# Query tiles of 128 and 192 keys, reordered opening transfers and 24 dummy passes in a fused attention and mixture-of-experts layer

### What is the reference?

```python
h = patches @ W + b + pos                        # 16 x 64 x 256
h = concatenate([h, txt], axis=1)                # 16 x 192 x 256
# attention on layernorm(h)
fluct = abs(x[:, -1] - x[:, -2])
scale = sigmoid(a * fluct.mean() + (1 - a) * fluct[0, 0])   # a = sigmoid(alpha)
half = floor(24 + (120 - 24) * scale).astype(int32) // 2
scores = where(abs(i - j) <= half, q @ k.T / sqrt(hd), -1e30)
out = softmax(scores) @ v                        # per head, then W_o, Wfc, bfc
h = h + out
# experts on layernorm(h): top-1 of 8, gelu(x @ W1 + b1) @ W2 + b2, times the gate
h = h + moe(h)
```

### What does the change do?

The tiles of a pair are cut anew. TA holds the ta blocks of both sequences, X0 the image and tb blocks of the first, X1 the tb and image blocks of the second. The four X steps have 128 keys for each head, with different keys for the upper and the lower 64 queries; the two TA steps have 192. At the opening TA, which needs no image rows, goes first; the transfers are in another order, and those of the mask, the biases and the output weights are issued once the text has landed. TensorE opens with 24 dummy matmuls instead of 14.

```diff
-FIRST = [("IMG", 0, 0), ("XT", 0, T0), ("XT", 0, T1), ("K", 0, T0), ("Q", 0, T0), ("K", 0, T1), ("Q", 0, T1),
-         ("XT", 0, TI), ("K", 0, TI), ("V", 0, T0)]
+FIRST = [("IMG", 0, 0), ("XT", 0, TA), ("K", 0, TA), ("V", 0, TA), ("XT", 0, X0), ("K", 0, X0), ("Q", 0, X0),
+         ("XT", 0, X1)]
...
 def halves(k):
-    return 4 if k % 6 < 4 else 2
+    return 2 if k % 6 < 4 else 4
...
+            sp.dma_start(alpha_c, alpha.partition_broadcast(128)).then_inc(last_in, 16)
             sp.dma_start(last2, txt_last).then_inc(last_in, 16)
-            sp.dma_start(alpha_c, alpha.partition_broadcast(128)).then_inc(last_in, 16)
-            for b in range(2):
-                sp.dma_start(h[:, b, :], txt[b]).then_inc(text_in[b], 16)
+            def text_rows(P):
+                for b in range(2):
+                    sp.dma_start(h[64 * b:64 * b + 64, TA, :], txt[2 * P + b, 0:64, :]).then_inc(text_in[TA], 16)
+                sp.dma_start(h[64:128, X0, :], txt[2 * P, 64:128, :]).then_inc(text_in[X0], 16)
+                sp.dma_start(h[0:64, X1, :], txt[2 * P + 1, 64:128, :]).then_inc(text_in[X1], 16)
             sp.dma_start(patch_sb[:, 0, :, :], patches[:, 0, :, :]).then_inc(patch_in[0], 16)
-            sp.dma_start(cst[:, :], const).then_inc(const_in, 16)
+            text_rows(0)
             sp.dma_start(posb_bc[:, :], pos.partition_broadcast(128)).then_inc(pos_in, 16)
             sp.dma_start(btok_bc, b_tok.partition_broadcast(128)).then_inc(pos_in, 16)
+            sp.dma_start(cst[:, :], const).then_inc(const_in, 16)
+            for t in (TA, X0, X1):
+                sp.wait_ge(text_in[t], 32 if t == TA else 16)
             sp.dma_start(dist_sb, dist).then_inc(dist_in, 16)
...
-            for i in range(14):
+            for i in range(24):
                 mm(bank[0][:, :].rearrange("p (a e) -> p a e", a=4), ones_b[:, :], wide_ones, start=True, stop=True)
...
-                lo, n = (0, 384) if t < TI else (384, 256)
+                lo, n = M_AT[t], 256 if t < TA else 384
...
-                if t < TI:
-                    for g in range(4):
-                        r = slice(32 * g, 32 * g + 32)
-                        mm(S[g][:, 0:384], qT[r, m, 128 * t:128 * t + 128], z[r, t, m, :], start=False, stop=True)\
-                            .then_inc(scored, 1)
-                else:
-                    (two heads x four banks x two sequences: 16 matmuls of 64 queries and 128 columns)
+                for g in range(4):
+                    r = slice(32 * g, 32 * g + 32)
+                    for half in range(2):
+                        q = qT[r, m, 128 * t + 64 * half:128 * t + 64 * half + 64]
+                        o = S[g][64 * half:64 * half + 64, 0:n]
+                        if t < TA:
+                            keys = z[r, :, t, m, 64 * half:64 * half + 128]
+                            last = mm(o.rearrange("p (a n) -> p a n", a=2), q, keys, start=False, stop=True)
+                        else:
+                            last = mm(o.rearrange("p (a n) -> p a n", a=2), q, z[r, :, half, m, 0:192], start=False,
+                                      stop=True)
+                    last.then_inc(scored, 1)
...
                 for s in range(2):
                     heads = [(2 * s + i, jj, 32 * (2 * i + jj)) for i in range(2) for jj in range(2)]
-                    if t < TI:
-                        (four matmuls of 128 columns, and four of 64 for the left 64 keys)
-                    else:
-                        (two sequences x four matmuls of 64 columns)
+                    for half in range(2):
+                        o = slice(128 * s + 64 * half, 128 * s + 64 * half + 64)
+                        for g, jj, r in heads:
+                            if t < TA:
+                                b, kind, chunk = t, V_IT if half == t else V_TT, jj
+                            else:
+                                b, kind, chunk = half, V_IT if half == jj else V_TT, 2 * jj
+                            last = mm(ps[r:r + HD + 1, o], v[:, b, kind + jj, 4 * m + g, :],
+                                      probT[:, g, 128 * chunk + 64 * half:128 * chunk + 64 * half + 64], start=True,
+                                      stop=True)
+                        for g, jj, r in heads if t == TA else ():
+                            last = mm(ps[r:r + HD + 1, o], v[:, half, V_LEFT_ODD if jj else V_LEFT_EVEN, 4 * m + g, :],
+                                      probT[:, g, 128 + 64 * half:192 + 64 * half], start=False, stop=True,
+                                      skip_group_check=True)
...
-                drained_inc(v.tensor_tensor(h[:, TI, :], bank_of(key)[:, 0:D], posb_bc[:, :], ALU.add), key)
+                v.tensor_tensor(h[0:64, X0, :], bank_of(key)[0:64, 0:D], posb_bc[0:64, :], ALU.add)
+                drained_inc(v.tensor_tensor(h[64:128, X1, :], bank_of(key)[64:128, 0:D], posb_bc[64:128, :], ALU.add),
+                            key)
...
-                if t == TI:
-                    for b, lo in ((0, V_LEFT_EVEN), (1, V_IMG_EVEN)):
-                        r = slice(64 * b, 64 * b + 64)
-                        v.tensor_tensor(vb[r, b, lo:lo + 2, :, 0:HD], ps[r, :, :, :], bias[r, :, :, :], ALU.add)
-                else:
-                    v.tensor_tensor(vb[:, t, V_TXT:V_TXT + 2, :, 0:HD], ps, bias, ALU.add)
+                for half in range(2):
+                    r = slice(64 * half, 64 * half + 64)
+                    b, lo = (half, V_TT) if t == TA else (t, V_IT if half == t else V_TT)
+                    v.tensor_tensor(vb[r, b, lo:lo + 2, :, 0:HD], ps[r, :, :, :], bias[r, :, :, :], ALU.add)
```

More of the change, by code:

```diff
@@ L143 @@
 DE = D + E
-V_TXT, V_LEFT_EVEN, V_IMG_ODD, V_IMG_EVEN, V_LEFT_ODD = 0, 2, 3, 4, 5
+V_TT, V_IT, V_LEFT_EVEN, V_LEFT_ODD = 0, 2, 4, 5
+M_AT, M_ALL = (0, 256, 512), 896
 def constants():
@@ L157, in constants @@
     c[:, C_REGION:C_REGION + 8] = REGION * np.arange(8)
-    c[:, C_TOK] = p + IMG - 2 * SEQ
-    c[:, C_TOK + 1] = p + IMG - SEQ
-    c[:, C_TOK + 2] = np.where(p < IMG, p - 2 * SEQ, p - IMG - SEQ)
+    c[:, C_TOK] = np.where(p < 64, p, p + 64) - 2 * SEQ
+    c[:, C_TOK + 1] = np.where(p < 64, p + 128, p - 64) - SEQ
+    c[:, C_TOK + 2] = np.where(p < 64, p + 64 - 2 * SEQ, p - SEQ)
     c[:, C_PAD] = TOK
@@ L176, in distances @@
 def distances():
[L178 to L185, removed]
+    img, ta, tb = np.arange(64), 64 + np.arange(64), 128 + np.arange(64)
+    c = np.zeros((128, M_ALL), np.float32)
+    left, right = np.concatenate([img, ta, tb]), np.concatenate([tb, ta, img])
+    for lo, upper, lower, keys_u, keys_l in ((0, img, tb, left[:128], left[64:]), (256, tb, img, right[:128], right[64:]),
+                                             (512, ta, ta, left, right)):
+        n = 2 * len(keys_u)
+        c[:64, lo:lo + n] = 2 * abs(upper[:, None] - np.tile(keys_u, 2)[None, :])
+        c[64:, lo:lo + n] = 2 * abs(lower[:, None] - np.tile(keys_l, 2)[None, :])
     return c
@@ L377, in fusion_kernel @@
         experts_in = sem("experts_in")
-        text_in = [sem(f"text_in{i}") for i in range(2)]
+        text_in = [sem(f"text_in{i}") for i in range(3)]
         filled = sem("filled")
@@ L498, in place_image_v, with place_a_v @@
+            def place_a_v(P):
                 v = vals[P % 2]
[L499 to L503, removed]
+                await_drained(sp, ("V", P, TA))
+                for b in range(2):
+                    src, dst = slice(64 * b, 64 * b + 64), slice(64 - 64 * b, 128 - 64 * b)
+                    sp.dma_start(v[dst, b, V_IT:V_IT + 2, :, :], v[src, b, V_TT:V_TT + 2, :, :])\
+                        .then_inc(v_placed[b], 16)
@@ L505, in load_text @@
             def load_text(P):
                 sp.wait_ge(xhat_ready, 3 * P)
-                sp.wait_ge(hb_ready, 3 * P - 1)
-                for b in range(2):
-                    sp.dma_start(h[:, b, :], txt[2 * P + b]).then_inc(text_in[b], 16)
+                sp.wait_ge(hb_ready, 3 * P)
+                text_rows(P)
             def rows_to_dram(P, t):
                 sp.wait_ge(xf_ready, ln2_count(P, t))
-                if t == TI:
-                    for b in range(2):
-                        r = (2 * P + b) * SEQ
-                        sp.dma_start(rows_dram[r:r + IMG, :], hx[64 * b:64 * b + 64, t, :]).then_inc(rows_out[t], 16)
-                else:
-                    r = (2 * P + t) * SEQ + IMG
-                    sp.dma_start(rows_dram[r:r + TXT, :], hx[:, t, :]).then_inc(rows_out[t], 16)
+                for half in range(2):
+                    r = ((2 * P, 2 * P) if t == X0 else (2 * P + 1, 2 * P + 1) if t == X1 else (2 * P, 2 * P + 1))[half] * SEQ
+                    r += ((0, 128) if t == X0 else (128, 0) if t == X1 else (64, 64))[half]
+                    sp.dma_start(rows_dram[r:r + 64, :], hx[64 * half:64 * half + 64, t, :]).then_inc(rows_out[t], 16)
@@ L613, in _ @@
                 sp.wait_ge(scattered[r], 16 * ((SLOT_TILES - r + 1) // 2))
```

(85 more changed lines are left out.)

164 lines of the change are left out of this document (75 added, 89 removed).

### What did one profiled run look like?

One profiled execution on the slowest core, in us unless ns is written; L12 is line 12 of the kernel. 1 busy time (PEld: TensorE's weight loads), 2 busy tenths in 40 slices (PEclk: granted clock), 3 DMA queues, 4 the chain that ended last, 5 costly groups with the idle time before them and its releaser, 6 DMA issues.

```text
span 566.8 us, 16453 instructions
## 1 busy us (share of the span) xinstructions
PE 530.2 (94%) x6071; PEld 444.4 (78%) x6072; DVE 304.0 (54%) x907; ACT 261.3 (46%) x842; POOL 211.5 (37%) x299
## 2 busy tenths in 40 slices
PE   6989999999999999998999899999999999999992
PEld 3767778678677676785867698889999999999981
DVE  4666787977978878879888636211111111111110
ACT  1356575564755755646656744243222333223330
POOL 5640254452642734616444236422222222222211
PEclk8989999999999999999999999999999999999997
DMA  7381311323123113331157321785555556555100
GB/s 252 112 324 43 108 45 28 103 43 96 53 45 110 41 29 104 44 110 40 26 172 254 140 94 39 248 319 188 197 197 204 202 197 204 197 193 205 60 12 0
DMA packets 28048, 71.99 MB, mean 127 GB/s; under 512 B 9599, under 2 KB 15744, under 8 KB 22738
## 3 DMA queue, kind: packets, MB, share of 16 engines
q1 hardware_dynamic: 22274, 58.24, 31.4%
q0 software_dynamic: 4736, 11.31, 6.6%
q10 hardware_dynamic: 976, 1.58, 0.9%
HBM read 59.22 MB, written 10.59 MB: 123 GB/s over the span
## 4 chain that ended last, share of the span: by engine, by line
PE 75%; DVE 13%; ACT 5%; issue 2%; DMA 1%; POOL 1%; SPq 0%; DVEq 0%; POOLq 0%
PE bank L864 19%; PE bank L879 19%; PE bank L663 6%; PE bank L773 5%; PE bank L649 4%; PE bank L668 3%; ACT prob L966 3%; PE bank L749 3%; DVE nmax L1171 3%; PE bank L796 3%; PE bank L701 3%; PE bank L741 2%; DMA w_sb<-in_patches 1%; PE bank L778 1%; PE bank L800 1%
## 5 line engine op out<-in xcount | busy, mean ns | idle before, releaser
L966 ACT ACTIVATE prob<-bank,nmax 128x192 f32<-128x192 f32 (+1 forms) x384 | 130.2, 429 | 85.1 <-DVE nmax L1171 85.1
L1040 ACT ACTIVATE hidT<-bank,w_sb 128x128 f32<-128x128 f32 x248 | 70.7, 368 | 150.1 <-PE bank L864 146.2
L864 PEld LDWEIGHTS bank<-tokT,w_sb 128*128 128x128 f32 x992 | 115.6, 192 | 3.7 <-issue 2.2
L864 PE MATMUL bank<-tokT,w_sb 128*128 128x128 f32 x992 | 116.3, 275 | 1.8 <-DVE probT L1180 1.1
L879 PE MATMUL bank<-w_sb,hidT 128*128 x496 | 112.8, 380 | 2.8 <-DVE y_sb L1406 2.8
L879 PEld LDWEIGHTS bank<-w_sb,hidT 128*128 128x128 f32 x496 | 91.7, 190 | 14.8 <-issue 3.7
L1171 DVE TENSOR_REDUCE nmax<-bank 128x2 f32<-128x384 f32 (+1 forms) x192 | 84.8, 504 | 20.9 <-PE bank L749 17.1
L1567 POOL DMA_INDIRECT out<-y_sb,tmeta x31 | 31.1, 1004 | 140.5 <-DVE y_sb L1406 137.3
L773 PE MATMUL bank<-cst,prob 128*128 128x128 f32 x384 | 57.8, 283 | 4.1 <-ACT probT L973 3.1
L1313 DVE COPY tokT<-bank 128x256 f32<-128x256 f32 x29 | 12.3, 424 | 87.0 <-PE bank L829 86.9
L773 PEld LDWEIGHTS bank<-cst,prob 128*128 128x128 f32 x384 | 42.4, 141 | 16.2 <-ACT probT L973 5.7
(11 more groups left out here) (200 smaller groups left out, 704.7 us busy)
## 6 DMA issues: line engine op xcount, KB each, us to landing
w_sb<-in_w SPq DMA_DIRECT2D x31, 1028.0 KB, 4.6
w_sb<-in_w SPq DMA_DIRECT2D x8, 1024.0 KB, 5.0
rows_scratch<-hx SPq DMA_DIRECT2D x16, 256.0 KB, 2.3
w_sb<-in_patches SPq DMA_DIRECT2D x1, 2304.0 KB, 8.1
h<-in_txt SPq DMA_DIRECT2D x16, 128.0 KB, 5.6
rows_scratch<-hx SPq DMA_DIRECT2D x16, 128.0 KB, 2.4
b_bc<-in_b SPq DMA_DIRECT2D x1, 1024.0 KB, 10.4
w_sb<-in_w_tok ACTq DMA_DIRECT2D x2, 384.0 KB, 4.6
```

Source lines behind the costliest of these rows:

```text
L864: last = mm(up_ps[r][n][:, 128 * (f % 4):128 * (f % 4) + 128], w1_sb[:, c, k * FF + 128 * f:k * FF + 128 * f + 128], tokT[:, r, k, :], sta ...
L966: last = a_(prob[:, k % 2, g, c], S[g][:, c], ACT.Exp, bias=nmax[:, g, i:i + 1])
L1040: last = a_(hidT[:, r, f, :], up_ps[r][n][:, 128 * (f % 4):128 * (f % 4) + 128], ACT.Gelu, bias=w1_sb[:, c, 2 * FF + f:2 * FF + f + 1])
```

### How long did it take before?

| | before |
|---|---|
| time, median of 3 runs | 567.9 us (566.61 to 569.32) |
| profiled execution | 568.92 us |
| its span | 566.8 us |
| TensorE matmul busy | 530.2 us (94%) |
| VectorE busy | 304.0 us (54%) |
| ScalarE busy | 261.3 us (46%) |
| GpSimd busy | 211.5 us (37%) |
| mean granted TensorE clock | 0.984 |
| share of TensorE in the chain that ended last | 75% |

### Faster or slower?

The kernel needs nearly the same time, 0.42% less.

| | before | after |
|---|---|---|
| median | 568.68 us (20 runs, 565.0 to 572.25) | 566.05 us (20 runs, 562.31 to 569.84) |
| ratio | 1 | 0.9958 [0.9939, 0.9977] |
| profiled execution | 568.92 us | 564.1 us |
| its span | 566.8 us | 562.2 us |

What follows compares the result with a forecast made beforehand. TensorE, busy for 94% of the span, was taken to bound the kernel. From 567.9 us, 13 came off in the pairs and 3 at the opening, and the last step added 0.5: 552.4 us, range 544 to 561.

Steps and rivals of the forecast that it cites:

- the sum: Whole kernel: 567.9 less 13 us in the pairs, less 3 at the opening, plus 0.5 for the last step, 552.4 us.
- ten more dummy passes and earlier patches: Opening: they fill most of 4.2 us of idling before the image product; scores about 4 us earlier, 3 net.
- eight turns of the probabilities: Each pair: 8 of 64 turns removed at 0.151 us each, 1.2 us of TensorE time.
- counted 1.6 as kept: Eight pairs: of 2.0 us a pair, 16 in all, 13 kept, as VectorE and ScalarE lose work too.
- the step with 192 keys for each head: TA step of a pair: scores at 0.95 us, near the image step it replaces (0.43 for half its scores).
- the times of the new scores: Scores in the pairs: an X step at 0.70 us, a TA step at 0.95; four X steps save 0.9 us.
- the way to a slower kernel that the forecast named: Scores' halves do not overlap in fp32: 1.9 us a pair more against 1.1 saved, near 574 us; slower: 0.04.
- the cost of the last step: End of the eighth pair: the longer last step gives back 0.5 us; the experts stay as they are.

### Why was the prediction wrong?

The prediction was 552.4 us against 567.9; the kernel took 566.05 against 568.68, a ratio of 0.9958 [0.9939, 0.9977]. The direction was right and the size was not: 2.6 us came of 15.5. The two profiled executions are 4.6 us apart, and there 10.9 us of the forecast are missing: 3.55 at the opening, which got 0.55 us longer where 3 us less had been counted on; 3.3 in the third pair, which a stall made 1.7 us longer instead of 1.6 shorter; 3.0 in the other seven pairs, which got 8.3 us shorter instead of 11.4; and 1.0 in the last step. So the whole gain came from the pairs, and the opening and the stall, neither of which the sum had right, account for nearly two thirds of what is missing.

**The opening was read from its slowest product, not from the path.** The forecast said: the image product runs at half the clock behind idling, ten more dummy passes and earlier patches mend that, the scores start 4 us earlier, 3 of them net. The product did go from 5.49 to 2.86 us and ended 4.9 us earlier, yet the first mask went from 24.44 to 24.99 us. Ten more passes did not fill most of the 4.2 us either: 24 took 7.23 us, where 14 took 5.63. With 14 passes instead of 24 the product took the same 2.86 us and the kernel 567.47 us, 0.9939 of the kernel before measured beside it, so not even the speed of the product came from the added passes; the patches, landing at 8.5 instead of 10.87 us, brought it. And the product was not on the path any more: its rows lay 3.5 us in the bank while VectorE finished the fluctuation, and behind them stood two norms on GpSimd and K and Q of the first X tile, which ran behind idle stretches at a granted clock of 0.58 (3.25 us for 16 instructions, where eight take 1.06 at full clock). With VectorE taking the image rows first, the mask came 1.1 us earlier. With the transfers put back in the old order it came at 27.18: the new tiles, whose first step needs the image rows for its queries and not only for its keys, make the opening 2.7 us longer even with the 24 passes, a term that the sum did not have, and the new order returns 1.5 to 2.2.

**In the pairs, TensorE lost less time than the sum had, and its time is not the pair's time.** The forecast took 2.0 us of TensorE time out of a pair, 1.2 of it from eight turns of the probabilities, and counted 1.6 as kept. In an undisturbed pair TensorE's busy time fell by 1.30 us (36.18 to 34.88) and the pair by 1.07 (37.30 to 36.23). Two terms were mis-sized. A turn was priced at busy time over count, 0.151 us; from start to start, six turns take 0.71 us, 0.12 each, so eight are worth 0.95 at most. And the step with 192 keys for each head, at 0.95 us of scores, was taken to cost no more than the image step that it replaces, whose two halves were added up; they overlap and took 0.69 us, the new step takes 0.90, and there are two in a pair.

What TensorE loses is not all the pair's either. With eight turns a pair put back, matmul time grew by 0.60 us and the pair by 0.30 only, and the kernel's ratio was 0.9962 [0.9939, 0.9984], where 1.2 us a pair would have made it slower than before. The traces show one reason: steps are paced in part by the ring from mask through scores, maxima and exponentials to the next mask. In the kernel before, two steps of six began their mask 0.05 us after the last exponential, in the kernel after one does, and there TensorE's other work has room to spare. In the other steps the mask comes 0.7 to 3.2 us after the last exponential. The work of a TA tile, with twelve turns where an image tile had eight, now falls into the last step of a pair, which was the longest already (7.50 to 7.99 us), and the first of the next (5.67 to 6.63), while the other four save 0.4 to 1.0 us each. How much of the 1.07 us comes from the turns, and how much from the shorter scores, maxima (1.42 instead of 1.95 us a step) and exponentials of the X steps, no run split.

The Trainium skill, "Perfetto Trace Analysis", section "Identifying the Most-Contended Engine", says that matmul busy time is a poor measure of how near TensorE is to its limit, and to use the share of peak flops (MFU) and the share of weight loads instead. The traces agree that matmul time overstates it: in an undisturbed pair before, matmuls were busy for 36.18 of 37.30 us (97%) and weight loads for 28.13 (75%), and in the kernel after 0.60 us more of matmul time cost 0.30. That the share of weight loads is the right measure, no run here shows.

**A stall that the forecast did not contain.** In the third pair the program writes its first table entries indirectly, and then transfers and all engines stand for some microseconds. In the kernel after that pair is 4.5 us longer than an undisturbed one, in five variants with these writes in the same place 5.4 to 7.0, in the one trace of the kernel before 1.7. With these writes moved to the next pair the third pair took 36.11 us and the fourth 41.53, so the writes bring the stall; that is shown. Why it is larger with the new tiles is not. In the one trace before, the last copy of values issued beside the writes was needed 9.6 us after its issue (116.27 to 125.90), in the kernel after 6.0 us (115.56 to 121.56, where TensorE begins to wait), which would fit; no run tested it.

**Right were** the times of the new scores: those of a step with 128 keys for each head in 0.69 us (0.70 forecast), with 192 keys in 0.90 (0.95), with the halves of the scores overlapping, so that the way to a slower kernel that the forecast named, 574 us without that overlap, did not happen. Too small was the cost of the last step, forecast as 0.5 us: from its mask to the end the kernel took 253.0 us instead of 251.5. In that step its last turns took 2.16 us instead of 1.49, and each of its two groups of products with the values 1.02 instead of 0.57.

### What carries over to other kernels?

A busy share of 94% does not make an engine's time the program's time: before pricing removed work by its duration, look whether the next step's start waits for that engine or for a ring through others, and take the price from a stretch where it does. Take it from start to start in a timeline: busy time over count adds in what neighbouring groups overlap. At an opening, follow the rows of the late tile from their landing to the first use; a product made twice as fast is worth nothing if its result then waits for another engine. When a change shortens the distance between a transfer's issue and its use, look where in the program transfers stall.

### What did the runs show of the hardware that was not expected?

- One small indirect write by GpSimd, in the first pair, with all 128 descriptors on one row, took 21.6 us to land, held text of 64 KB for 20.1 us (2.3 elsewhere), and the engines did next to nothing for 8.5 us (0.46 us of ScalarE), TensorE in the midst of a group of matmuls. The later writes of table entries, from the pair after the first ones on, stall nothing in the traces. What holds the engines' issue is open. The Trainium skill, "DMA: Bandwidth & Descriptors", section "Back-pressure in remote DMA", says that a stalled write also stalls the other queues of its DMA engine; it says this of transfers between cores. The held text would fit, but no run here shows that it is the same mechanism.
- After 1.60 us of idling behind fourteen dummy passes TensorE ran the image product at full clock (granted 1.00, 2.86 us); after 3.81 us behind twenty-four passes it took 4.30 us (granted 0.66), and after 4.20 us behind fourteen 5.49 us (granted 0.51).
- Fp32 matmuls of 64 queries on the two column halves of the same 32 rows overlap: 16 instructions of 256 columns take 0.69 us where one takes 0.40.
